# FFN 12 moved to the end, FFN 13 split by columns around tile 14's transposes, and two engine orders changed

### Which function is being tuned?

```python
x = x + _L0_attn_ref(_layernorm(x), Q, K, VO)
x = x + _L0_ffn_ref(_layernorm(x), weight)

# attention, rank 64
scores = (x Q^T)(x K^T)^T / sqrt(1024)
out = softmax(scores) @ (x @ VO)
# ffn
w_scale = mean(|w|) + 1e-8
w_q = clip(round(w / w_scale), -1, 1)
a_scale = max(|x|, axis=-1) + 1e-8
a_q = round(clip(x / a_scale * 127, -128, 127))
y = (a_q @ w_q^T) * (w_scale * a_scale / 127)
```

### What does the change do?

- FFN 12 leaves its slot (119, among the `pv_half` matmuls) and comes behind the projection of tile 15.
- The transposes of tile 13 and their copy move from slot 121 to slot 124, and the transposed tile 13 gets a buffer of its own.
- FFN 13 comes as two column parts of eight matmuls each, with the transposes of tile 14 between them.
- VectorE takes `back(14)` ahead of `residual(15)`; `out_rows(12)` comes in the end, and `out_rows(13)` behind `round_last`.
- ScalarE copies the transposes of tile 14 ahead of the centring of tile 15.
- The bank pairs of the FFNs 12 to 14 are dealt anew.

```diff
-AT_SLOT = {k + (7 if t < 8 else 4): t for k, t in VO_SLOT.items()}
-FF_SLOT = {k + (11 if t < 8 else 6): t for k, t in VO_SLOT.items() if t < 13}
+AT_SLOT = {k + (7 if t < 8 else 4): t for k, t in VO_SLOT.items() if t < 13}
+AT_SLOT[124] = 13
+FF_SLOT = {k + (11 if t < 8 else 6): t for k, t in VO_SLOT.items() if t < 12}
...
-TAIL = [("V", 15), ("F", 13), ("T", 14), ("F", 14), ("T", 15), ("F", 15)]
+TAIL = [("V", 15, None), ("F", 12, None), ("F", 13, 0), ("T", 14, None), ("F", 13, 1), ("F", 14, None),
+        ("T", 15, None), ("F", 15, 0), ("F", 15, 1)]
...
-PAIRS += [("V", 14, 4), ("V", 15, 0), ("F", 13, 2), ("F", 14, 4), ("F", 15, 0)]
+PAIRS += [("V", 14, 4), ("V", 15, 0), ("F", 12, 2), ("F", 13, 4), ("F", 14, 2), ("F", 15, 0)]
...
-        aTt = [OT[0][:, 1024 * r:1024 * (r + 1)] for r in range(2)]
+        aTt = [OT[0][:, 1024 * r:1024 * (r + 1)] for r in range(3)]
...
-            return aqT[:] if t < TC else aTt[t - TC]
+            return aqT[:] if t < TC - 1 else aTt[t - TC + 1]
...
             residual(14)
             stats(14)
+            back(14)
             residual(15)
-            back(14)
             stats(15)
-            out_rows(13)
+            out_rows(12)
             back(15)
             round_last()
+            out_rows(13)
             settle()
             out_rows(14)
             out_rows(15)
...
             rounded()
+            evict_aT(14)
             centre(15)
             rstd2(15)
-            evict_aT(14)
             evict_aT(15)
...
+            def ffn_part(t, oh):
+
+                b = PAIR_OF["F", t]
+                e.wait_ge(a_aT, t + 1)
+                pair_free("F", t)
+                for j in range(DC):
+                    last = e.matmul(pb[b + oh][:], aT_of(t)[:, 128 * j:128 * j + 128],
+                                    wq[:, 1024 * j + 512 * oh:1024 * j + 512 * oh + 512],
+                                    start=(j == 0), stop=(j == DC - 1))
+                if oh == 1 or t == NQ - 1:
+                    last.then_inc(t_f, 1)
```

More of the change, by code:

```diff
@@ L588, in evict_aT @@
                 e.wait_ge(t_aT, t + 1)
[L589 to L592, removed]
+                if t >= TC - 1:
                     e.wait_ge(t_vo, TL)
+                elif t:
+                    e.wait_ge(t_f, t)
                 e.copy(out=aT_of(t), in_=pbh[6]).then_inc(a_aT, 1)
@@ L769, in ffn @@
                 pair_free("F", t)
[L770 to L777, removed]
                 for j in range(DC):
@@ L840, in _ @@
             project_chunk(DC - 1)
-            for kind, t in TAIL:
+            for kind, t, part in TAIL:
                 if kind == "V":
@@ L845, in _ @@
                     apose(t)
+                elif part is None:
+                    ffn(t)
                 else:
-                    ffn(t)
+                    ffn_part(t, part)
     return nc
```

### What did one profiled run look like?

The page is one execution under the profiler, slowest core; times in us unless marked ns, Lnnn a source line. Parts: engine busy times, 40 slices in busy tenths (PEclk is TensorE's granted clock), DMA queues, the critical chain, the costliest instruction groups (busy, mean ns, idle before and its releaser), DMA issues.

```text
span 509.8 us, 8416 instructions; the slowest of 8 cores (502.5 to 509.8 us)
## 1 busy us (share of the span) xinstructions
PE 451.0 (88%) x2500; PEld 240.0 (47%) x2546; DVE 268.6 (53%) x500; ACT 196.7 (39%) x336; POOL 229.7 (45%) x170
## 2 busy tenths in 40 slices
PE   0268687599999999999999999999999999999966
PEld 0244344244444444444444544444466766667722
DVE  2768883477688772442606243342616444854182
ACT  0688987166735562423232223233230111111030
POOL 5798885088868888535343233444330000000000
PEclk9986877899999999999999999999999999999988
DMA  8996666910000000002021111202020722111012
GB/s 218 311 289 204 239 247 186 204 26 1 0 2 3 0 1 1 0 3 83 1 82 42 42 44 40 84 1 82 2 84 21 226 86 83 42 42 44 1 41 84
DMA packets 11739, 40.66 MB, mean 80 GB/s; under 512 B 1200, under 2 KB 1200, under 8 KB 11696
## 3 DMA queue, kind: packets, MB, share of 16 engines
q1 hardware_dynamic: 10512, 37.75, 21.5%
q0 software_dynamic: 1184, 2.36, 3.2%
HBM read 34.08 MB, written 8.39 MB: 83 GB/s over the span
## 4 chain that ended last, share of the span: by engine, by line
PE 74%; issue 7%; DMA 6%; ACT 6%; DVE 5%; DVEq 0%; POOLq 0%; SPq 0%; ACTq 0%
PE pb L690 33%; PE pb L780 8%; PE pb L735 7%; PE pb L701 7%; PE pb L682 6%; PE pb L663 5%; PE pb L654 3%; ACT PT L522 3%; PE pb L645 3%; DMA hx<-xb 2%; DMA PT<-xb 2%; DMA y<-hx 2%; PE pb L761 1%; ACT xn L514 1%; DVE tst L387 1%
## 5 line engine op out<-in xcount | busy, mean ns | idle before, releaser
L690 PE MATMUL pb<-PT,xn 128*128 128x512 bf16 x748 | 191.9, 380 | 1.9 <-ACT PT L554 0.4
L258 POOL TENSOR_TENSOR ssum<-ssum,PT 128x512 f32<-128x512 f32 x120 | 138.5, 1154 | 100.0 <-ACT PT L554 90.8
L554 ACT ACTIVATE PT<-pb 128x512 bf16<-128x512 f32 x128 | 74.3, 598 | 136.2 <-PE pb L682 136.2
L690 PEld LDWEIGHTS pb<-PT,xn 128*128 128x128 bf16 x768 | 74.5, 98 | 91.4 <-issue 9.3
L306 DVE TENSOR_REDUCE pmax<-pb 128x1 f32<-128x512 f32 x128 | 85.6, 689 | 31.2 <-PE pb L663 30.9
L376 DVE SCALAR_TENSOR_TENSOR hx<-pb,rinv,hx 128x512 f32<-128x512 f32 x24 | 16.9, 746 | 103.6 <-PE pb L735 78.8
L701 PE MATMUL pb<-PT,xn 128*128 128x256 bf16 x512 | 59.0, 273 | 0.0
L645 PE MATMUL pb<-ident,xn 128*128 128x128 bf16 x256 | 25.1, 259 | 36.4 <-ACT xn L514 19.8
L243 POOL TENSOR_SCALAR xn<-PT,mv,rstd 128x1024 bf16<-128x1024 f32 x13 | 49.0, 3778 | 12.1 <-ACT rstd L510 12.1
L735 PE MATMUL pb<-VOc,OT 128*128 128x512 bf16 x231 | 53.5, 379 | 0.4
L701 PEld LDWEIGHTS pb<-PT,xn 128*128 128x128 bf16 x512 | 49.8, 98 | 8.3
(11 more groups left out here) (88 smaller groups left out, 372.0 us busy)
## 6 DMA issues: line engine op xcount, KB each, us to landing
PT<-xb SPq DMA_DIRECT2D x30, 512.0 KB, 5.4
hx<-xb SPq DMA_DIRECT2D x18, 512.0 KB, 3.6
y<-hx SPq DMA_DIRECT2D x12, 512.0 KB, 2.9
PT<-wt SPq DMA_DIRECT2D x8, 512.0 KB, 4.4
VOc<-vo POOLq DMA_DIRECT2D x1, 2048.0 KB, 22.5
y<-PT SPq DMA_DIRECT2D x3, 512.0 KB, 2.6
y<-PT SPq DMA_DIRECT2D x2, 256.0 KB, 2.1
KQT<-kq POOLq DMA_DIRECT2D x1, 256.0 KB, 9.0
```

The costliest lines, as they stand in the source:

```text
L258: e.tensor_tensor(out=acc, in0=first, in1=PT[n % 2][:, 512 * kb:512 * kb + 512], op=OP.add).then_inc(g_sum, 1)
L554: e.activation(out=PT[n % 2][:, 512 * kb:512 * kb + 512], in_=pb[2 + kb % 2][:], func=AF.Exp).then_inc(a_exp, 1)
L690: last = e.matmul(pb[c % 2][:], xn[:, 1024 * kb + 128 * c:1024 * kb + 128 * c + 128], PT[n % 2][:, 512 * kb:512 * kb + 512], start=(kb == ...
```

### How fast was the old version?

| what | before |
|---|---|
| time, median of 3 runs | 510.8 us (509.49 to 511.61) |
| profiled execution: its time / span of its slowest core | 511.31 us / 509.8 us |
| spans of the eight cores | 502.5 to 509.8 us |
| TensorE matmul busy | 451.0 us (88%) |
| VectorE, ScalarE, GpSimd busy | 268.6, 196.7, 229.7 us |
| mean granted TensorE clock, core 0 | 0.960 |
| share of the chain that ended last: TensorE, issue, ScalarE, VectorE | 74%, 7%, 6%, 5% |

### Faster or slower?

New time over old: 0.9928, so faster.

The changed kernel takes 506.77 us (median of 5 runs, 506.25 to 508.30) against 511.2 us before (median of 5 runs, 509.49 to 511.61). The ratio is 0.9928 with a 95% interval of 0.9908 to 0.9948, so it is faster by 0.7%, some 3.7 us by the ratio; the two medians lie 4.4 us apart. All ratios, and the time given for the move alone, leave out runs in a slower state in which cores of one die or of both are granted a lower clock (one of the four runs of the move alone, 519.35 us, and one of the 17 of the kernel before, 567.58 us). The profiled execution took 506.77 us, with spans of 497.1 to 505.1 us.

The account below looks back on a forecast made before the run. TensorE was taken to bound the kernel until the last projection, behind it the chains of tiles 14 and 15. FFN 15 starting at 497.7 against 502.93 took 5.2 us off the end; forecast 506.0 us, range 504.0 to 508.8.

Parts of the forecast that it names:

- FFN 12's move into TensorE's hole: FFN 12, about 3.5 us, leaves the full stretch for TensorE's idle 3.05 and 1.85 us before tile 14's transposes and FFN 14.
- Tile 14's transposes earlier: On TensorE, tile 14's transposes come 4.0 us earlier, at 488.3: 3.5 from FFN 12, 0.5 from tile 14's earlier maximum.
- The serial link through ScalarE: Tile 15's centring (1.25 us) waits for tile 14's transposes and copy (1.85); tile 15's transposes start near 495.5, FFN 15 at 497.7.
- FFN 15's clock: Before FFN 15 TensorE idles about 3.1 us out of 3.7, so the clock could fall and FFN 15 take 2.7 us longer.
- the way to the other side: Strongest rival: clock falls at FFN 15, about 508.4 us left, within 0.5%; the chance of within 0.5% was 0.19.
- the way from tile 15's projection to FFN 15: Stretch behind the last projection, with FFN 14 at full clock; FFN 15 starts at 497.7 against 502.93, FFN 12's 3.5 us included.
- The other rival of the forecast: On top of FFN 15's fallen clock, FFN 12's late read-out holds FFN 14 too: 511.5 us; no chance of its own given.

Follow-up runs that it names:

- the move alone: The changed kernel with FFN 13 whole and VectorE's and ScalarE's orders of before: 504.70 us, ratio 0.9898 against the kernel before.
- the orders alone: The kernel before with only VectorE's and ScalarE's two engine orders changed, FFN 12 in its slot and FFN 13 whole: 509.1 us, ratio 0.9982.

### Why was the prediction nearly right?

The forecast was 506.0 us, 4.8 us off, with most of the chance on faster; measured were 506.77 us and a ratio of 0.9928, 3.7 us off.

**The main cause of the gain is FFN 12's move into TensorE's hole.** With the move but FFN 13 whole and the two engine orders of before, the kernel takes 504.70 us, ratio 0.9898 (0.9872 to 0.9924), no less gain than the whole change has. It pays twice. The stretch that FFN 12 left is 3.1 us shorter in the mean of the eight cores of the changed kernel (106.8 to 103.7 us; 3.6 between the quickest cores), where 3.5 was forecast. And FFN 14 runs at full clock: 3.61 us against 5.4 to 6.5 before (mean 5.84). With the move alone FFN 14 starts 12.6 us behind the projection of tile 15, just as before, so FFN 12 costs nothing in the hole, and the 2.2 us that FFN 14 lost is all by which the way from that projection to FFN 15 shortens (20.3 to 18.05 us). What the move brings along, tile 13's later transposes, the new bank pairs and the later output rows, was not tried by itself.

**Tile 14's transposes earlier, by putting its maximum ahead of tile 15's residual.** Forecast at 9.6 us behind the projection of tile 15; measured 9.61 to 9.66 on the eight cores, 10.12 before, and 10.12 to 10.16 with the old engine orders and the rest of the change kept. Right, and the wait ahead of them is 0.81 to 0.86 us where under 1 was forecast. It wins nothing in the end, because tile 15's chain, and not FFN 14, ends last there.

**The serial link through ScalarE.** The forecast saw that tile 15's centring would stand behind the copy of tile 14's transposes, and put tile 15's transposes 16.8 us behind the projection and FFN 15 at 19.0; measured were 16.74 and 18.75. The link's size was right. Most of the 0.3 us on FFN 15 is a misread row: the last row of the kernel before, from which the forecast took 2.24 us from those transposes to FFN 15, holds 15 of the 16 matmuls, and on cores with all 16 this is 2.02 us. What the forecast did not ask is whether the old order would do better once the hole is filled. It does: with the old engine orders and the rest of the change kept, tile 15's rounding is done before FFN 14 is, FFN 15 starts at 18.05 us, and the kernel takes 504.15 us, ratio 0.9889 (0.9867 to 0.9912). The new orders alone, on the kernel before, had brought 20.3 down to 19.2, because there a slow FFN 14 was last; with the move, tile 15's own chain is last, and the same orders lengthen it.

**The step that was mis-sized: FFN 15's clock.** The sum took FFN 15 at its full-clock length and named a fallen clock there, 2.7 us long, only as the way to the other side. In the changed kernel it did fall on five of eight cores, where FFN 15 took 5.05 to 5.30 us, a price of 1.4 to 1.7 us. TensorE idles 1.31 to 1.34 us ahead of tile 15's transposes and 1.41 us behind them; with both gaps filled by matmuls that nothing reads, FFN 15 took 3.61 us on all eight cores at a granted clock of 1.00, with the stores still beside it. With the old engine orders and the rest of the change kept, where no gap stands ahead of tile 15's transposes, it took 3.61 us on every core too. The time with the filled gaps, 505.97 us, could not be told from the changed kernel's, so this price is shown in the traces and not in the time.

In the sum, the forecast had 3.5 us (FFN 12's place) plus 1.7 (the way from tile 15's projection to FFN 15), or 5.2, and then said 4.8 without a reason for the difference; that this brought it nearer was luck. Measured, in the mean of the eight cores, were 3.1 plus 1.6 (20.3 to 18.76) less 1.0, by which the way from FFN 15's start to the core's end grew (6.99 to 7.94 us). That gives 3.7 us, as the ratio does, though a mean of cores is not the time of the slowest one, which the ratio goes by. The other rival of the forecast, a late read-out of FFN 12 that holds up FFN 14, is not in the trace: FFN 14 follows FFN 13 without a wait.

### What carries over to other kernels?

Work that can run at any time is worth more in a hole of the bounding engine than in a full stretch: here it paid its own length, and the clock of what comes behind the hole. When a hole is filled, the wait that ends last changes, so orders of the helper engines that won time with the hole can cost time without it; try the move with the old orders first. Read every gap that a change leaves for the clock of the work behind it, on all cores, not on the slowest alone.

### What did the runs show of the hardware?

The granted clock did not fall at one place of the program. On the slowest core of the changed kernel FFN 15 ran for 0.85 us at full clock, then 3.40 us at 0.50, then at 1.00 again; on two more cores the fall came about 0.3 and 0.5 us into FFN 15. On the last two it came 0.4 to 0.5 us ahead of FFN 15, in the gap behind tile 15's transposes, as on core 7, where FFN 15 starts at 493.00 us:

```profile
core 7: us, PE busy (x), PEclk, DMA share, GB/s
490.70:492.40 1.70, 0.61 (x8) 1.00 0.00 0
492.50:493.00 0.50, 0.00 (x1) 0.52 0.22 90
```

In the kernel before, the clock fell ahead of FFN 14 on all eight cores: on core 0 it was 0.51 in the gap from 493.00 to 494.70 us, ahead of FFN 14 at 494.73, and on core 1 it was 0.50 already from 490.30 us, ahead of tile 14's transposes at 490.94, which then took 1.01 us instead of 0.61. So a fall came in a gap on some cores and behind it, in work that had begun at full clock, on others. The Trainium skill, "TensorE: Matmul & The Clock Gate", section "What's actually happening", lists two states for this gate, 1.2 and 2.4 GHz; the windows at 0.50 and 1.00 agree.

It also fell on some cores only, with the same program and gaps equal to some hundredths of a microsecond: on five of eight after idle gaps of 1.31 to 1.34 and 1.41 us with 0.61 us of transposes between them, and both lengths of the first gap stand on cores with a fall and on cores without one. It fell on none of eight after 1.62 and 1.41 us with the whole of FFN 14, 3.61 us, between them (the move alone). Behind 2.5 to 3.1 us, transposes and 1.4 to 1.9 us, in the kernel before and with the orders alone, it fell on all. What tells the five cores from the three was not tried.
